# Six edits in a twelve-stage perceiver kernel: statistics beside the feed forward, two store queues, expert bookkeeping and pair sums, narrow key and value heads

**Trace summary.** The page is one execution under the profiler, slowest core; times in us unless marked ns, Lnnn a source line. Parts: engine busy times, 40 slices in busy tenths (PEclk is TensorE's granted clock), DMA queues, the critical chain, the costliest instruction groups (busy, mean ns, idle before and its releaser), DMA issues. The chain is left out here.

```text
span 2116.4 us, 43257 instructions
## 1 busy us (share of the span) xinstructions
PE 1869.3 (88%) x16870; PEld 1443.8 (68%) x16870; DVE 1114.6 (53%) x2749; ACT 795.3 (38%) x2272; POOL 629.7 (30%) x685
## 2 busy tenths in 40 slices
PE   7998877989999899879999869997588899996795
PEld 6886657964667665679999747775444477664585
DVE  6775771254166437855555455556744455355312
ACT  3662250122066524223333235552500566535042
POOL 2321213510044302340233213332201456412564
PEclk9999988999999999989999979998689999996798
DMA  2222026954034110052888531111011355200487
GB/s 106 62 67 46 3 104 216 328 160 143 18 97 105 48 53 3 18 179 93 314 317 315 188 130 49 50 42 40 2 50 53 91 155 156 70 3 2 144 294 237
DMA packets 116381, 240.78 MB, mean 114 GB/s; under 512 B 26704, under 2 KB 75376, under 8 KB 109424
## 3 DMA queue, kind: packets, MB, share of 16 engines
q1 hardware_dynamic: 93936, 118.72, 18.8%
q0 software_dynamic: 21744, 119.15, 15.5%
q10 hardware_dynamic: 528, 0.52, 0.1%
HBM read 212.06 MB, written 23.13 MB: 111 GB/s over the span
## 5 line engine op out<-in xcount | busy, mean ns | idle before, releaser
L78 PE MATMUL PS<-consts 128*128 128x256 f32 x504 | 124.7, 404 | 32.1 <-PEq L84 15.5
L78 PEld LDWEIGHTS PS<-consts 128*128 128x128 f32 x504 | 100.7, 203 | 52.2 <-issue 20.0
L1893 POOL TENSOR_TENSOR l1x_probs<-l1x_probs,l1x_total 128x512 f32<-128x512 f32 x64 | 65.1, 1040 | 209.7 <-DVE l1x_total L2113 209.7
L1448 PE MATMUL PS<-weights,l0x_ctxT 128*128 128x256 f32 x512 | 120.5, 389 | 3.0 <-ACT l0x_vr L1530 3.0
L970 PE MATMUL PS<-l1f_xT,l1f_slot 128*128 128x128 f32 x1024 | 117.0, 275 | 0.0
L970 PEld LDWEIGHTS PS<-l1f_xT,l1f_slot 128*128 128x128 f32 x1024 | 115.7, 192 | 0.1
L1448 PEld LDWEIGHTS PS<-weights,l0x_ctxT 128*128 128x128 f32 x512 | 95.8, 192 | 17.6 <-issue 4.3
L2594 POOL TENSOR_TENSOR l2x_probs<-l2x_probs,l2x_total 128x512 f32<-128x512 f32 x64 | 65.1, 1040 | 139.4 <-DVE l2x_total L2768 139.4
L226 ACT ACTIVATE std<-moments,eps 128x8 f32<-128x8 f32 x14 | 4.2, 301 | 247.3 <-DVEq L164 136.3
L970 PE MATMUL PS<-HT,weights 128*128 (+1 forms) x512 | 63.3, 288 | 9.9 <-DVE l1f_gated L1077 9.9
L1072 DVE SCALAR_TENSOR_TENSOR l1f_product<-PS,l1f_slot,l1f_side 128x128 f32<-128x128 f32 x128 | 36.1, 345 | 64.9 <-ACT l1f_side L1028 64.9
(11 more groups left out here) (630 smaller groups left out, 4706.3 us busy)
## 6 DMA issues: line engine op xcount, KB each, us to landing
l0x_ctxT<-in_ctxT_dram SPq DMA_DIRECT2D x32, 257.0 KB, 2.6
l1x_ctxT<-in_ctxT_dram SPq DMA_DIRECT2D x32, 257.0 KB, 2.9
l2x_ctxT<-in_ctxT_dram SPq DMA_DIRECT2D x32, 257.0 KB, 2.7
l3x_ctxT<-in_ctxT_dram SPq DMA_DIRECT2D x32, 257.0 KB, 2.6
l3x_rows<-ctx_rows_dram SPq DMA_DIRECT2D x32, 257.0 KB, 3.4
l1x_probsT<-in_ctx_dram SPq DMA_DIRECT2D x32, 256.0 KB, 3.1
l3x_ctx<-in_ctx_dram SPq DMA_DIRECT2D x32, 256.0 KB, 2.8
weights<-in_pack_dram SPq DMA_DIRECT2D x1, 5252.0 KB, 16.5
```

Source lines behind the costliest of these rows:

```text
L78: self.nc.tensor.matmul(self.PS[:, bank, 0:2 * P], self.ident, self.consts[:, 0:2 * P], start=True, stop=True)
L1448: last = nc.tensor.matmul(PS[:, 2 * (b % 2) + k, half * D:(half + 1) * D], ctxT[b % 2][:, c, half * P:(half + 1) * P], kw[:, c, k * D:(k + ...
L1893: nc.gpsimd.tensor_tensor(p, p, bcast(total[b % 2][:, 2 * n:2 * n + 2], 2, KEYS), ALU.mult).then_inc(probs_done, 1)
```

**Timings so far.**

| | us |
|---|---|
| median of 3 runs | 2118.7 (2118.45 to 2126.5) |
| the profiled execution's own time | 2118.13 |
| its span | 2116.4 |
| TensorE matmul busy | 1869.3 (88%) |
| VectorE busy | 1114.6 (53%) |
| ScalarE busy | 795.3 (38%) |
| GpSimd busy | 629.7 (30%) |
| mean granted TensorE clock | 0.937 of full speed |

**Task.**

```python
# layer 0: cross attention; a feed forward with one of 8 experts per token
# layer 1 cross attention, with a gated feed forward beside it
out = attention(q, k, v) @ Wo + (silu(gate) * up) @ Wff2
# layer 1 feed forward: two of 8 experts per token, and a shared one
h = swiglu((xt @ ew1 + eb1) * (xt @ ew3 + eb3))
acc + ce[:, None] * (h @ ew2 + eb2)                  # summed over experts
shared = swiglu((xt @ sw1 + sb1) * (xt @ sw3 + sb3)) @ sw2 + sb2
# layer 2 self attention: 16 query heads, 4 key and value heads
q = (x @ w_q).reshape(B, S, 16, 16)
k = (x @ w_k).reshape(B, S, 4, 16)
v = (x @ w_v).reshape(B, S, 4, 16)
q, k = rope(rms(q)), rope(rms(k))
k, v = jnp.repeat(k, 4, axis=2), jnp.repeat(v, 4, axis=2)
# layer 3 feed forward: two of 6 experts per token
out = jnp.einsum('ebsd,bse->bsd', gelu(x @ W1 + b1) @ W2 + b2, combine)
```

**Change tried.**

- Layer 0 cross attention: the eight stores of attention rows are issued by SyncE and ScalarE in turn, not by SyncE alone.
- Layer 1 cross attention: the context's flips move from feed forward step 2 to step 6, the first four gated products are made among the last eight statistics, and 10 + 3 dummy matmuls go.
- Expert stages: TensorE no longer waits right behind its counts for the places to be computed; 19 more dummy matmuls in layer 0, 15 more in layer 3.
- Layer 1 experts: places, weight rows and shares are computed behind the first three shared tiles; the down bias is a column block of the expert's weights, added where the result leaves PSUM, and the shared expert's bias is added by GpSimd; the loop over shared tiles is unrolled.
- Layers 1 and 3 experts: the weighted sum of two gathered rows becomes matmuls with diagonal matrices of the shares, and one addition per two tiles. The rows of a token tile's two choices lie side by side in DRAM, so that one DMA gathers both.
- Layer 2 self attention: 4 key and value heads are projected (320 columns of queries and keys for 512, 64 of values for 256), normed and rotated, and repeated as they are written into their tiles.

```diff
 class SelfAttention ...
-                last = nc.tensor.matmul(PS[:, 4 + t % 2, :], xT[:, c, t * P:(t + 1) * P], wqk[:, c, :], start=(c == 0), stop=(c == 1))
+                last = nc.tensor.matmul(PS[:, 4 + t % 2, 0:self.width], xT[:, c, t * P:(t + 1) * P], wqk[:, c, :], start=(c == 0), stop=(c == 1))
-                last = nc.tensor.matmul(PS[:, 6 + t % 2, 0:D], xT_v[:, c, t * P:(t + 1) * P], wv[:, c, :], start=(c == 0), stop=(c == 1))
+                last = nc.tensor.matmul(PS[:, 6 + t % 2, 0:16 * self.kv_heads], xT_v[:, c, t * P:(t + 1) * P], wv[:, c, :], start=(c == 0), stop=(c == 1))
 class Rotation: def combine
+        first, second = self.pairs(at.Q[:, t, :])
+        nc.vector.tensor_tensor(first, cosines[:, 0, 0:16], sines[:, 1, 0:16], ALU.subtract)
+        nc.vector.tensor_tensor(second, cosines[:, 1, 0:16], sines[:, 0, 0:16], ALU.add)
+        first, second = (half.rearrange("p (k r) d -> p k r d", r=each) for half in self.pairs(at.K[:, t, :]))
+        once = lambda buffer, k: bcast(buffer[:, k, 16:at.heads], 2, each)
+        nc.vector.tensor_tensor(first, once(cosines, 0), once(sines, 1), ALU.subtract)
+        nc.vector.tensor_tensor(second, once(cosines, 1), once(sines, 0), ALU.add).then_inc(at.qk_rows, 1)
 class Places: def tensor
-        pe.wait_ge(self.done, 1)
 class SortedExperts: def load
-            for k in range(self.K):
-                sp.dma_start(self.gathered[:, k, 2 * g:2 * g + 2, :], by_token[:, k, 2 * g:2 * g + 2, :]).then_inc(self.gather_done[g], 16)
+            sp.dma_start(self.gathered[:, n * g:n * (g + 1), :], by_token[:, n * g:n * (g + 1), :]).then_inc(self.gather_done[g], 16)
 def scatter
-                                                (down_dram, self.down_in, self.down_done, slice(self.up_width, None))):
+                                                (down_dram, self.down_in, self.out_copied if self.kind == "swiglu" else self.down_done, slice(self.up_width, None))):
+    def sum_pairs(self, pe):
+        pe.wait_ge(self.diagonal_set, self.K * NT)
+        for g in range(NT // 2):
+            pe.wait_ge(self.gather_done[g], 16)
+            for t in (2 * g, 2 * g + 1):
+                for k in range(self.K):
+                    done = nc.tensor.matmul(PS[:, g, (t % 2) * D:(t % 2 + 1) * D], self.diagonal[:, k, t, :], self.gathered[:, self.K * t + k, :], start=(k == 0), stop=(k == self.K - 1))
+            done.then_inc(self.pair_done, 1)
+    def diagonals(self, act, shares, tiles):
+        for t in tiles:
+            for k in range(self.K):
+                self.core.nc.scalar.activation(self.diagonal[:, k, t, :], self.core.ident, ACT.Copy, scale=shares[k][:, t:t + 1]).then_inc(self.diagonal_set, 1)
 def vector: copy_out
+            if self.kind == "swiglu":
+                nc.vector.tensor_tensor(self.out[j][:], PS[:, 7, 0:D], self.weights[j]["b2"], ALU.add).then_inc(self.out_copied, 1)
 def vector: the end
-        for t in range(NT):
-            ...
-                    done = nc.vector.scalar_tensor_tensor(x, y, weights[k][:, t:t + 1], x, ALU.mult, ALU.add)
+        for g in range(NT // 2):
+            ...
+            done = nc.vector.tensor_tensor(x, y, x, ALU.add)
 def l0_cross
+            for t in range(0, NT, 2):
+                store_attention(sp, t)
...
+            for t in range(1, NT, 2):
+                store_attention(act, t)
 def l0_feed_forward
-            core.keep_busy(7, 35)
+            core.keep_busy(7, 54)
+            pe.wait_ge(ex.places.done, 1)
 def l1_cross
-                if n == 2:
+                if n == 6:
                     pe.wait_ge(q_copied, 2 * HB)
-                    core.keep_busy(5, 10)
                     cn.tensor(pe)
...
-            cn.vector_stats(dve, slots)
+            cn.vector_stats(dve, slots, make_hidden, B - 8)
 def l1_feed_forward
-            bias.tensor(pe, gate, weighed, b2)
...
+            nc.gpsimd.tensor_tensor(core.X[:], core.X[:], bcast(shared_b2[:], 1, NT), ALU.add).then_inc(shared_out, 1)
...
-            ex.places.vector(dve, (first, second))
...
+                if n == 0:
+                    ex.places.place_rows(dve, (first, second))
+                elif n == 1:
+                    ex.places.place_weights(dve)
+                elif n == 2:
+                    ...
 def l3_feed_forward
+            core.keep_busy(0, 15)
+            pe.wait_ge(ex.places.done, 1)
             bias.tensor(pe, gate, weighed, b2)
```

More of the change, by code:

```diff
@@ L93, in __init__ @@
     def __init__(self, core, layer):
-        self.mem, self.at = core.weights[layer % 2], 2 * EXPERTS[layer][1] if layer in EXPERTS else 0
+        self.mem, self.at = core.weights[layer % 2], 2 * EXPERTS[layer][1] + EXPERTS[layer][2] if layer in EXPERTS else 0
     def take(self, *shape):
@@ L120, in load_weights @@
         for part, columns in (("up", slice(0, width - 4 * D)), ("down", slice(width - 4 * D, width))):
-            sp.dma_start(mem[:, columns], core.dram[f"experts{layer}_{part}"][n - 1]).then_inc(core.shared_in, 16)
+            sp.dma_start(mem[:, columns], core.dram[f"experts{layer}_{part}"][n - 1, :, 0:columns.stop - columns.start]).then_inc(core.shared_in, 16)
 class Steps:
@@ L419, in values @@
     def values(self, t):
-        return self.V[:, t, :].rearrange("p (h d) -> p h d", d=16)
+        rows = self.V[:, t, :].rearrange("p (h d) -> p h d", d=16)
+        return rows if self.kv_heads == 16 else bcast(rows, 2, 16 // self.kv_heads)
     def set_ones(self, pool, batch_of):
@@ L658, in combine @@
     def combine(self, dve, t):
-        nc, (first, second) = self.core.nc, self.pairs(self.at.QK[:, t, :])
+        nc, at = self.core.nc, self.at
         cosines, sines = self.cosines[t % 2], self.sines[t % 2]
@@ L740, in vector @@
         dve.wait_ge(self.done, 1)
+    def vector(self, dve, choices):
+        self.place_rows(dve, choices)
+        self.place_weights(dve)
 RING = 3
@@ L799, in __init__ @@
         self.gather_done = [sem(f"gather_done{g}") for g in range(4)]
[L800 to L805, removed]
+        width, mem = EXPERTS[layer][1], core.weights[layer % 2]
+        if shared:
+            self.slots = [sb("slot0", [P, width + extra])[:], mem[:, width:2 * width + extra], sb("slot2", [P, width + extra])[:]]
+        else:
+            self.slots = [sb("slot0", [P, width])[:], mem[:, width:2 * width], mem[:, 0:width]]
+        self.shared = self.views(mem[:, 0:width]) if shared else None
+        self.weights = [self.views(slot) for slot in self.slots]
+        self.up_width = up_width
     def views(self, mem):
@@ L824, in over @@
         count = steps and eng is self.core.nc.vector
[L826 to L833, removed]
-        first()
[L836 to L842, removed]
+        first()
+        for n in range(self.begin):
+            turn(*divmod(n, RING), n < self.S)
+        with eng.Fori(0, self.trips) as i:
+            if count:
+                self.core.dve_step.enter(i, RING * steps)
+            for n in range(self.begin, self.begin + RING):
+                turn(i + n // RING, n % RING, False)
+            if count:
+                self.core.dve_step.leave(self.trips)
         for n in range(self.begin + RING * self.trips, self.N):
@@ L988, in turn @@
             up(q, j, shared)
-            if isinstance(n, int) and n == 0:
-                between()
+            if shared:
+                between(n)
             if not isinstance(n, int) or n:
@@ L1033, in turn, with vector @@
                         nc.scalar.activation(self.sigmoid[:], self.gated[:], ACT.Sigmoid, scale=1.702).then_inc(self.sigmoid_done, 1)
+            if shared:
+                between(n)
         self.over(act, lambda: S or copy_rows(0, 0), turn, lambda: None)
-    def vector(self, dve, weights, between=lambda: None, final=False):
+    def vector(self, dve, between=lambda n: None, final=False):
         nc, PS, X, S, step = self.core.nc, self.core.PS, self.core.X, self.S, self.core.dve_step
@@ L1091, in turn @@
                 read_targets(*after(q, j))
+            if shared:
+                between(n)
         self.over(dve, lambda: S or read_targets(0, 0), turn, lambda: copy_out(*divmod(self.N - 1, RING), False), steps=4 if self.kind == "swiglu" else 0)
-        between()
-        for t in range(NT):
[L1096 to L1102, removed]
-                    done = nc.vector.scalar_tensor_tensor(x, y, weights[k][:, t:t + 1], x, ALU.mult, ALU.add)
-                if k < self.K - 1:
-                    step(dve, done)
+        for g in range(NT // 2):
+            x, tiles = X[:, 2 * g:2 * g + 2, :], (2 * g, 2 * g + 1)
+            if self.K == 2:
+                dve.wait_ge(self.pair_done, g + 1)
+                y = PS[:, g, :].rearrange("p (t d) -> p t d", t=2)
+            else:
+                dve.wait_ge(self.gather_done[g], 16)
+                y = self.gathered[:, 2 * g:2 * g + 2, :]
+            done = nc.vector.tensor_tensor(x, y, x, ALU.add)
             if final:
```

(21 more changed lines are left out.)

173 lines of the change are left out of this document (107 added, 66 removed).

**Forecast.** TensorE was taken to bound most of the span, so its waits and dummy matmuls count. The terms -8 - 5 - 5 - 5 - 2 + 1 = -24 us, from 2118.7, gave 2095 us, range 2078 to 2111.

**Effect.**

| | before | changed |
|---|---|---|
| median, us | 2118.57 (4 runs) | 2087.61 (4 runs, 2086.83 to 2092.2) |
| the profiled execution's own time, us | 2118.13 | 2087.61 |
| its span, us | 2116.4 | 2085.8 |
| mean granted TensorE clock | 0.937 | 0.953 |

What follows compares the result with a forecast made beforehand.

Steps and rivals of the forecast that it cites:

- TensorE's 9.9 us wait for the first gated product goes, 2 us come back: -8: Layer 1 experts, start: places and shares move behind the first three shared tiles, about 2 us of wait remain: -8 us.
- The wider expert rows stay hidden behind TensorE: Layer 1 experts: another 0.13 MB of bias columns per expert tile was thought to stay hidden.
- The end of the layer 1 experts gains 5, by diagonal sums that start earlier and leave a warm clock.: Layer 1 experts, end: bias products go, 11 us of diagonal products start about 4 us earlier, next layer starts warmer: -5 us.
- Layer 2 self attention gains 5, by shorter projections, with VectorE's four operations for two as a loss.: Layer 2 self attention: projecting 384 of 768 columns shortens TensorE and ScalarE, VectorE combines in four operations, not two: -5 us.
- Layer 1 cross attention gains 5, since thirteen dummies go and 2 us come back as a wait.: Layer 1 cross attention: thirteen dummy products, 7 us, go; some 2 us return as a wait behind the statistics: -5 us.
- Stores from two queues and the moved dummies of layer 0 gain 2 together.: Layer 0: stores from two queues, and dummy matmuls moved into an existing wait, -2 us together.
- Layer 3 experts lose 1: 3 gained at the start, 4 lost at the end.: Layer 3 experts: start gains about 3 us; 32 cold diagonal instructions make the end 4 us later: +1 us net.
- The strongest way to the other side: Expert stages: 23 sorted tiles each wait about 1 us, both diagonal sums run cold, 14 us each: 2130 us; slower 0.04.

**Why the prediction was right, and which terms were mis-sized.**

The forecast was 24 us less and 2095 us; measured were 31 us less and 2087.6, inside the stated range. The main cause of the gain is two edits, each of which shortens work of VectorE that TensorE waited for: the bookkeeping of the layer 1 experts and the heads of layer 2. With the layer 1 places, weight rows and shares put back ahead of the first shared tile the kernel took 2097.7 us, 10 more; with the narrow heads of layer 2 alone the kernel before fell from 2116.5 to 2105.0. Together these are 21 of the 31 us.

The total is nearer than its terms, and that is in part luck. Layer 2 self attention gave 6 us more than forecast, layer 1 experts with the stage behind them 4 more, layer 1 cross attention 4 less, layer 3 experts came out 3 worse, and 4 of the 31 us lie in stages that the forecast does not name, most of it in two whose code did not change and whose granted clock was higher in this profile.

- *TensorE's 9.9 us wait for the first gated product goes, 2 us come back: -8.* Right: 0.9 us of that wait is left and 1.4 came back as two short waits behind it. The last down product of the stage came 9.8 us earlier, 1 us of it because the flips of rows ahead of the wait ran at a granted clock of 1.00 instead of 0.67 (2.94 us for 3.90). The shared tiles have room for the pieces on VectorE.
- *The wider expert rows stay hidden behind TensorE.* Right: from the first sorted up product to the last down product the layer 1 experts took 214.5 us before and 215.1 after, and in neither does TensorE wait for their weights.
- *The end of the layer 1 experts gains 5, by diagonal sums that start earlier and leave a warm clock.* The size was near, 4.8 us; the cause was wrong. With the sums back on VectorE the end still took 20.0 us against 24.1 before, and the whole kernel 2085.3 us, no slower than with diagonal sums. So 4.1 us come without them: the products of the bias and VectorE's 2.29 us addition of them no longer stand ahead of the sums, which start 7.3 us behind the last down product, when the gathered rows land, and not 11.4. (The rows also come by half as many DMAs, which was not run alone.) Both ways VectorE's two passes of statistics per pair of tiles stay on the path. The next stage took 2.4 us less; its first four products took 1.02 us for 1.88, the rest is no more than what that stage varies by.
- *Layer 2 self attention gains 5, by shorter projections, with VectorE's four operations for two as a loss.* Mis-sized by half: 10.8 in the stage, 11.4 with this part alone. By the timelines the projections gave about what was forecast for the whole, 5.0 us, and VectorE, taken for a loss, gained 5.8; no run separates the two for the keys. Each operation became shorter: 0.95 and 0.41 us turned into 0.60 and three times 0.28, and norm, cosine products and reduction fell too, so a tile's run went from 4.12 to 3.16 us. With only the values narrow, which shortens the projections but not the rotation, the kernel took 2115.3 us against 2116.5. The Trainium skill, page "VectorE: DVE Perf Modes", section "The TRN2 errata — SBUF-src ops pay a fixed extra latency per instruction", gives (N + 151) / 0.96 ns for a float32 addition of two tensors with N elements each, checked there at 512 and 2048; by it 512, 320 and 128 elements take 0.69, 0.49 and 0.29 us as an estimate, and the trace agrees (0.69, 0.49, 0.28) but for the first of a tile's four combining operations (0.60).
- *Layer 1 cross attention gains 5, since thirteen dummies go and 2 us come back as a wait.* Mis-sized: 0.7 in the stage, within what a stage varies by (310.1 to 313.4 us in three profiles with the old code of this stage, 309.1 to 312.2 in eight with the new). What comes back was put too low, and the clock at nothing. Behind the flips TensorE now stands 2.23 us for the fifth gated product, and its next 7 instructions take 4.97 us at a granted clock of 0.61, most of that time at 1.2 GHz. With the flips one step later and two more products ahead of them the wait and the slow stretch are gone, and the stage took 307.1 us.
- *Stores from two queues and the moved dummies of layer 0 gain 2 together.* About right as a sum, -3.5 and +1.9, and not by its parts: the stage with the moved dummies did not gain. With all stores on one queue again TensorE's wait for the attention rows is 3.19 us, with two 1.29, so the stores' part is 1.9 us. The other 1.6 are 32 instructions behind the wait that took 5.47 us before and 3.84 in the changed kernel, at a granted clock of 0.70 and 1.00; with one queue again they took 3.84 too.
- *Layer 3 experts lose 1: 3 gained at the start, 4 lost at the end.* They lost 3.8, and neither term came. At the end the diagonal sums cost less than forecast: from the last down product on it is 20.1 us against 18.4 before, 1.7 more, and 18.0 with VectorE's sums put back. The 3 us at the start did not come: from the end of TensorE's last counts to its first sorted product it is 38.2 us before, and 37.2 and 37.7 in two profiles of the changed kernel. TensorE is through with the bias and its dummies 2 to 3 us earlier, but then the first sorted tiles wait for GpSimd, which issues two weight loads and then sixteen scatters 1.28 us apart. With the scatters ahead of the loads it is 33.7 us, the stage took 155.6 us and layer 0 experts 142.4, against 159.9 and 149.1 in the changed kernel, and the whole 2082.1 us.
- The rest of the +3.8 is not shown to be of the change. TensorE began its last counts in that stage 13.3 us after the norm in the kernel before, 14.9 us in the changed kernel and 16.6 us in the same kernel profiled again; the same 32 instructions of the router took 3.7, 5.1 and 6.3 us, at a granted clock of 1.00, 0.70 and 0.57. The kernel before with narrow heads alone, whose layer 3 is the old one, had 16.4 us. The Trainium skill, page "TensorE: Matmul & The Clock Gate", section "What's actually happening", says that the number of matmuls at the lower clock varies between runs of the same kernel, depending on how the clock gate stands at the kernel's start; in the middle of a kernel the two profiles of the changed one show the like.
- *The strongest way to the other side: each of 23 sorted tiles waits 1 us for wider rows, and both diagonal sums run cold, 14 us each: 2130 us.* The first half did not happen; the second did in part, 8.9 us each, of which the first 3.8 at a granted clock of 0.53 in layer 1. The price does not add up either: 23 us and twice 3 us on top of the 11 us per sum already counted give 2124 us.

What stays open: why the sorted rows of layer 0 land up to 3 us later in some profiles, and so whether the 19 added dummies there are worth anything. Taking both sets of added dummies out gave 2092.1 us against 2090.1, which the intervals do not separate; layer 0 experts took 153.2 us then against 149.1 and 149.7, layer 3 experts no more than with them. With all attention stores on one queue again the kernel took 2094.2 us, and the stage accounts for only 2 us of that. How much wider the expert rows could become before TensorE waits for them was not tried.

A version with the scatters first, the flips one step later behind two more products, dummies ahead of the layer 1 sums and VectorE's sums in layer 3 took 2068.8 us, ratio 0.9788 (0.9764 to 0.9812) to the kernel before, 21 us under the changed kernel beside it.

**What to carry to other kernels.**

Name the engine that paces the stage and price its operations one by one at their new widths: here an operation with half the elements cost more than half (0.28 us for 128, 0.41 for 256), so more but narrower operations can cut either way and have to be summed. A dummy matmul has no price of its own: before it is taken out or put in, look for the wait it fills. Thirteen fewer, 7 us by the forecast, gave 0.7 us, because a wait and a slow clock behind it came in their place. An edit that lets TensorE come earlier gains nothing where another engine's sequence, here GpSimd's scatters, already sets the time. When two edits share a stage's end, put one of them back alone before crediting either; here the plain one (bias in the weights, with the joined gather) carried 4.1 us in layer 1, and the clever one (sums on TensorE) 0.7 there and a loss in layer 3.

**What the runs showed of the hardware.**

Sixteen indirect stores from GpSimd of 128 rows each, 16 x 128 rows of 257 floats or 2.1 MB in all, came 1.27 to 1.28 us apart in layer 3, whether they stood behind the weight loads or ahead of them, and 1.30 to 1.33 in layer 1: some 20 us for such a scatter. Where they stood in GpSimd's order moved layer 3 by 4 to 6 us, while taking 15 dummies from TensorE there moved it by no more than profiles differ.

The same 32 diagonal instructions took 8.9 us behind 7.5 us of idle time (8.5 to 10.2 in the other profiles) and 7.17 us behind dummies, and VectorE's additions followed at 1.73 us per pair of tiles either way. A wait does not always cost the clock. In the four profiles with one store queue TensorE waited 3.2 to 3.7 us for the attention rows; the 32 instructions behind the wait took 5.47 us in two of them (granted clock 0.70 in the kernel before) and 3.84 us in the other two (1.00 in the changed kernel with one queue).
